# GpSimd takes the first span's guess of roots, choice of experts and places; units in another order

## The diff under test

VectorE no longer makes the guess of the first span's roots, the inputs of its exponentials, the one-hots and copies of its choice, the second weight, or its places; GpSimd makes them, one instruction after another, each waiting for the one before. VectorE keeps maxima, indices, the two sums and products with the counts. Five semaphores hand the work over. GpSimd writes a comparison of two tensors as a subtraction and a comparison with zero, and a fused instruction of VectorE as two. All eight strings of ORDER are replaced by permutations of them; two are shown.

```diff
@@ -59,14 +59,14 @@
 M_AT = (5, 21)
 
 ORDER = [
-    "SSSSSSSMSSSSSTSTSTTTSTTTSSTSSTSTSASAAMSSASTTSTSTSTTTAMTSTTSTSTSTSTASTTSTTSATSTSTSTTTAASTSTST",
...
-    "TSTTYTSTMAAYTSTSTTTSTSASTTTSTSASTYTTSTSAASTTSTTSTAMTTSTTSAAYTSTTSTSTTSTASTTTSAA",
...
+    "SSSSSSSMSSSSSTSSTTTSTTTTSTSSSTSTSSASAMSSAASTTSTSTSTTSTATSTTSTSTSTSTAMTTSTSTTSTSTSAATSTTTSTSTSSAA",
...
+    "TSTTYTTSAAMTSTTSTTSTSATTSSATSTYTTSTSTASTTSTTSATSTTSAAAMTTYTYTSTSTSTTAATSTTT",
...
 ]
 
 DISPATCH_AT = [73, 75, 77, 79, 81, 83, 84, 85, 86, 87, 88, 89, 90, 91, 92, 93]
@@ -374,7 +374,6 @@
         st_done = sem("st_done")
         mv_done = sem("mv_done")
         xn_done = [sem(f"xn_done{c}") for c in range(NCH)]
-        guess_done = sem("guess_done")
         roots_done = sem("roots_done")
         last_bias = sem("last_bias")
         rinv_done = sem("rinv_done")
@@ -426,6 +425,11 @@
         ex_ready = sem("ex_ready")
         ex_done = sem("ex_done")
         sel_done = sem("sel_done")
+        top_done = sem("top_done")
+        first_ex = sem("first_ex")
+        first_sel = sem("first_sel")
+        counts_done = sem("counts_done")
+        first_placed = sem("first_placed")
         rows_ready = sem("rows_ready")
         fw_in = sem("fw_in")
         fw_done = sem("fw_done")
@@ -735,7 +739,8 @@
 
             def dispatch(t, k):
                 if t in SPAN_STARTS and k == 0:
-                    pool.wait_ge(rows_ready, SPAN_STARTS[t] + 1)
+                    if SPAN_STARTS[t]:
+                        pool.wait_ge(rows_ready, SPAN_STARTS[t])
                     pool.wait_ge(u_done, SPANS[SPAN_STARTS[t]][1])
                     if SPAN_STARTS[t] == 2:
 
@@ -755,8 +760,13 @@
             def first_roots(piece):
 
                 v, t, dst = newton[:, 0:2, 0:TPB], newton[:, 2:4, 0:TPB], rstd[:, :, 0:TPB]
-                if piece == 1:
-                    pool.wait_ge(guess_done, 1)
+                if piece == 0:
+
+                    pool.wait_ge(mv_done, TT + TPB)
+                    after(pool.tensor_scalar(v[:, 0, :], mv[:, 0:TPB, 1], LN_EPS, None, ALU.add))
+                    after(pool.tensor_scalar(v[:, 1, :], mv[:, 0:TPB, 1], 1.0 + RMS_EPS, LN_EPS * RMS_EPS, ALU.mult, ALU.add))
+                    after(pool.tensor_scalar(dst.bitcast(I32), v.bitcast(I32), -0.5, float(0x5F3759DF), ALU.mult, ALU.add))
+                    return
                 after(pool.tensor_tensor(t, dst, dst, ALU.mult))
                 after(pool.tensor_tensor(t, t, v, ALU.mult))
                 after(pool.tensor_scalar(t, t, -0.5, 1.5, ALU.mult, ALU.add))
@@ -772,10 +782,71 @@
                 after(pool.tensor_tensor(t, rstd[:, 0, 0:TPB], rstd[:, 1, 0:TPB], ALU.mult))
                 pool.tensor_tensor(views(0)[0](RINV), t, newton[:, 1, 0:TPB], ALU.mult).then_inc(rinv_done, 1)
 
+            def first_choice(piece):
+
+                arr, arr3, arr8 = views(0)
+                r = slice(*SPANS[0])
+                urow = u_rows[:, r, :]
+                if piece == 0:
+                    pool.wait_ge(top_done, 1)
+                    ex = col(EXPS, 9)[:, r, :]
+                    after(pool.tensor_tensor(ex[:, :, 0:8], arr8(LG), wide_col(mx8[:, r, 0:1], E_NUM), ALU.subtract))
+                    after(pool.tensor_tensor(ex[:, :, 8:9], mx8[:, r, 1:2], mx8[:, r, 0:1], ALU.subtract))
+                    pool.sem_inc(first_ex, 1)
+                elif piece == 1:
+                    after(pool.tensor_copy(arr3(IDX1), ix8[:, r, 0:1]))
+                    after(pool.tensor_copy(arr3(IDX2), ix8[:, r, 1:2]))
+                elif piece == 2:
+                    eno = bass.AP(tensor=expert_no.tensor, offset=expert_no.offset,
+                                  ap=[list(expert_no.ap[0]), [0, TPB], [1, E_NUM]])
+                    for one, idx in ((ONE1, IDX1), (ONE2, IDX2)):
+                        after(pool.tensor_tensor(arr8(one), wide_col(arr3(idx), E_NUM), eno, ALU.subtract))
+                        after(pool.tensor_scalar(arr8(one), arr8(one), 0.0, None, ALU.is_equal))
+                elif piece == 3:
+                    pool.tensor_tensor(sel_b[:, 0:TPB * E_NUM].rearrange("p (t e) -> p t e", e=E_NUM),
+                                       arr8(ONE1), arr8(ONE2), ALU.add).then_inc(first_sel, 1)
+                else:
+                    for idx_i in (IDX1, IDX2):
+                        after(pool.tensor_scalar(arr(idx_i + 2), arr(idx_i), float(CAP), None, ALU.mult))
+                    after(pool.tensor_copy(urow[:, :, C + 2:C + 3], arr3(IDX1)))
+                    after(pool.tensor_copy(urow[:, :, C + 3:C + 4], token_no[:, r].rearrange("p (t a) -> p t a", a=1)))
+
+            def first_places(piece):
+
+                arr, arr3, arr8 = views(0)
+                r = slice(*SPANS[0])
+                if piece == 1:
+
+                    pool.wait_ge(counts_done, 1)
+                    after(pool.tensor_tensor(arr3(W2), col(EXPS, 9)[:, r, 8:9], arr3(W1), ALU.mult))
+                    after(pool.tensor_scalar(arr(O1), arr(POS1), float(CAP), None, ALU.is_ge))
+                    after(pool.tensor_scalar(arr(O2), arr(POS2), float(CAP), None, ALU.is_ge))
+                    after(pool.tensor_tensor(arr(BASE1), arr(BASE1), arr(POS1), ALU.add))
+                    after(pool.tensor_tensor(arr(BASE2), arr(BASE2), arr(POS2), ALU.add))
+                elif piece == 2:
+                    after(pool.tensor_tensor(arr(OVF), arr(O1), arr(O2), ALU.add))
+                    after(pool.tensor_scalar(arr(OVF), arr(OVF), 1.0, None, ALU.min))
+                    for n, (o, base) in enumerate(((O1, BASE1), (O2, BASE2))):
+                        after(pool.tensor_scalar(arr(o), arr(o), FAR, None, ALU.mult))
+                        after(pool.tensor_tensor(arr(o), arr(o), arr(base), ALU.add))
+                        after(pool.tensor_copy(slot_no[:, n, r], arr(o)))
+                else:
+                    after(pool.tensor_scalar(arr(O1), arr(OVF), 0.0, None, ALU.is_equal))
+                    urow = u_rows[:, r, :]
+                    for n, w_i in enumerate((W1, W2)):
+                        after(pool.tensor_tensor(urow[:, :, C + n:C + n + 1], arr3(O1), arr3(w_i), ALU.mult))
+                    pool.sem_inc(first_placed, 1)
+
             for what in PLAN:
                 kind = what[0]
-                if kind == "RS":
+                if kind == "CHOOSE":
+                    if what[1] == 0:
+                        first_choice(what[2])
+                elif kind == "POS":
                     if what[1] == 0 and what[2]:
+                        first_places(what[2])
+                elif kind == "RS":
+                    if what[1] == 0:
                         first_roots(what[2])
                 elif kind == "UB":
                     if what[1] == 0:
@@ -875,7 +946,7 @@
                 act.activation(part_f[i][c % 2][:, 1, :], qk_rest[i], ACT.Copy).then_inc(part_mid, 1)
 
             def token_exp(b):
-                act.wait_ge(ex_ready, b + 1)
+                act.wait_ge(ex_ready if b else first_ex, max(b, 1))
                 part = col(16, 9)[:, SPANS[b][0]:SPANS[b][1], :]
                 act.activation(part, part, ACT.Exp).then_inc(ex_done, 1)
 
@@ -1093,7 +1164,9 @@
                                        stop=True)
                 else:
 
-                    pe.wait_ge(sel_done, c + 1)
+                    pe.wait_ge(first_sel, 1)
+                    if c:
+                        pe.wait_ge(sel_done, c)
                     first, end = SPANS[c]
                     w = (end - first) * E_NUM
                     pe.matmul(ps_slot[:, slot, 0:w], below_b[:, :], sel_b[:, first * E_NUM:end * E_NUM],
@@ -1463,14 +1536,9 @@
                 n = SPANS[b][1] - SPANS[b][0]
                 v, t, dst = newton[:, 0:2, 0:n], newton[:, 2:4, 0:n], rstd[:, :, r]
                 if piece == 0:
-                    if b == 0:
-
-                        dve.wait_ge(part_lo, 2 * NCH)
                     dve.tensor_scalar(v[:, 0, :], mv[:, r, 1], LN_EPS, None, ALU.add)
                     after(dve.tensor_scalar(v[:, 1, :], mv[:, r, 1], 1.0 + RMS_EPS, LN_EPS * RMS_EPS, ALU.mult, ALU.add))
                     root_guess(dst, v)
-                    if b == 0:
-                        dve.sem_inc(guess_done, 1)
                 else:
                     root_step(dst, v, t)
 
@@ -1488,6 +1556,8 @@
                 n = SPANS[b][1] - SPANS[b][0]
                 dve.wait_ge(slot_full, k + 1)
                 if b == 0:
+
+                    dve.wait_ge(part_lo, 2 * NCH)
                     dve.wait_ge(rinv_done, 1)
                 logits = ps_slot[:, k % 2, 0:n * E_NUM]
                 if b >= 1:
@@ -1540,6 +1610,8 @@
                 for t in pieces_of(b, piece):
                     ins = dve.max_index(ix8[:, t, :], mx8[:, t, :], arr8(LG)[:, t - SPANS[b][0], :])
                 after(ins)
+                if b == 0 and piece == 1:
+                    dve.sem_inc(top_done, 1)
 
             def choose_experts(b, piece):
 
```

(26 more changed lines are left out.)

## What the kernel has to compute

```python
x = x + attn(_layernorm(x))                  # softmax((q k^T + bias) / sqrt(8)) v, causal, 16 heads
u = _layernorm(x)
probs = softmax(u @ Wr); w_topk, e_topk = top_k(probs, 2)
oh = one_hot(e_topk.reshape(-1), E)
pos = take_along_axis(cumsum(oh, axis=0) - 1, e_flat[:, None], axis=1)[:, 0]
keep = pos < CAPACITY
buf = zeros((E, CAPACITY, H)).at[e_flat, pos].set(repeat(u, 2), mode='drop')
h = _rms(buf, norm_w[:, None, :])
buf_out = (gelu(h @ Wg) * (h @ Wu)) @ Wd + buf
combined = u + sum of the two w_topk * buf_out[e, pos] * keep
fout = gelu(_rms(u, f_norm) @ fWg) * (_rms(u, f_norm) @ fWu) @ fWd + u
x = x + where(any of the two places >= CAPACITY, fout, combined)
```

## Baseline

| | us |
|---|---|
| median of 3 runs | 417.8 |
| the profiled execution | 413.8, its span 411.5 |
| PE busy | 372.1 (90%) |
| DVE (VectorE) busy | 313.7 (76%) |
| POOL (GpSimd) busy | 270.4 (66%) |
| ACT (ScalarE) busy | 219.6 (53%) |
| 203 to 213 us: PE / DVE / POOL busy | 8.31 / 9.20 / 5.93 |
| 229 to 250 us: PE / DVE / POOL busy | 18.83 / 17.84 / 13.29, granted TensorE clock 0.92 |
| 41 to 82 us: PE busy | 36.69 of 41 |
| 82 to 206 us: PE busy | 41.00 + 41.00 + 42.00 of 124 |
| 315 to 411 us: PE busy | 76.77 of 96 |

### Its profile

How to read it: one execution, slowest core, us unless ns; L and a number is a source line. 1 busy time by engine, 2 the same in 40 slices (tenths; PEclk the granted TensorE clock), 3 DMA queues, 4 the chain that set the end, 5 groups by cost and what they waited for, 6 DMA issues and landing times.

```text
span 411.5 us, 7210 instructions
## 1 busy us (share of the span) xinstructions
PE 372.1 (90%) x2494; PEld 182.3 (44%) x2494; DVE 313.7 (76%) x719; ACT 219.6 (53%) x428; POOL 270.4 (66%) x243
## 2 busy tenths in 40 slices
PE   8986789999999999999989989999987479999891
PEld 2432344445435435455534623543343355566540
DVE  3795898877887878888898799779668837757546
ACT  1660155776866866766867775675884303233120
POOL 8367067478758988667777765989851644666630
PEclk9998999999999999999999998999999979999996
DMA  9495494302734203982403300000650122232136
GB/s 233 107 302 140 94 198 80 69 2 51 145 80 79 42 2 58 284 219 50 71 3 57 63 2 1 9 18 20 216 158 8 47 77 49 80 102 73 46 121 217
DMA packets 31660, 37.75 MB, mean 92 GB/s; under 512 B 5829, under 2 KB 26117, under 8 KB 31301
## 3 DMA queue, kind: packets, MB, share of 16 engines
q1 hardware_dynamic: 25578, 30.19, 31.2%
q0 software_dynamic: 2240, 4.21, 3.3%
q10 hardware_dynamic: 3808, 2.92, 2.5%
HBM read 28.84 MB, written 12.75 MB: 101 GB/s over the span
## 4 chain that ended last, share of the span: by engine, by line
PE 72%; DVE 15%; DMA 4%; issue 3%; POOL 2%; ACT 2%; SPq 1%; DVEq 0%; POOLq 0%; ACTq 0%
PE ps_slot L1037 14%; PE ps_av L1160 13%; PE ps_st L1130 13%; PE ps_slot L1041 5%; DVE neg_max L1402 5%; PE ps_slot L1240 4%; PE ps_st L1230 3%; PE ps_st L981 3%; PE ps_st L1139 2%; PE ps_slot L1211 2%; PE ps_av L1232 2%; PE ps_st L1232 2%; PE ps_slot L1191 2%; DVE probs L1436 1%; DMA q_parts<-part_all 1%
## 5 line engine op out<-in xcount | busy, mean ns | idle before, releaser
L927 ACT ACTIVATE probs<-ps_st 128x512 f32<-128x512 f32 (+1 forms) x304 | 157.9, 577 | 85.6 <-PE ps_st L1130 83.4
L1402 DVE TENSOR_REDUCE neg_max<-ps_slot 128x1 f32<-128x640 f32 (+7 forms) x176 | 174.4, 1027 | 32.8 <-PE ps_slot L1041 30.2
L734 POOL TENSOR_TENSOR probs<-probs,f_all 128x960 f32<-128x960 f32 (+2 forms) x65 | 123.7, 1905 | 8.4 <-ACT probs L927 3.4
L1037 PE MATMUL ps_slot<-k_stack,q_stack 128*128 128x512 bf16 (+3 forms) x384 | 101.5, 331 | 9.4 <-DVE neg_max L1402 4.5
L1130 PE MATMUL ps_st<-q_stack,k_stack 128*128 128x512 bf16 (+3 forms) x384 | 96.3, 329 | 0.5 <-DMA q_stack<-max_rows 0.5
L1160 PE MATMUL ps_av<-probs,v_all 128*9 128x512 f32 (+3 forms) x768 | 76.0, 488 | 1.9 <-DVE probs L1436 1.8
L731 POOL TENSOR_SCALAR_AFFINE_SELECT probs<-probs 128x512 f32<-128x512 f32 x58 | 36.9, 637 | 54.7 <-ACT probs L927 54.4
L1041 PE MATMUL ps_slot<-b_all,flip_b 128*128 128x240 bf16 (+2 forms) x288 | 65.5, 253 | 0.0
L1037 PEld LDWEIGHTS ps_slot<-k_stack,q_stack 128*128 128x128 bf16 x384 | 35.0, 98 | 52.7 <-issue 13.7
L1130 PEld LDWEIGHTS ps_st<-q_stack,k_stack 128*128 128x128 bf16 x384 | 34.1, 99 | 41.1 <-ACT probs L927 25.0
L744 POOL DMA_INDIRECT slots<-token_rows,slot_no x32 | 35.2, 1099 | 25.0 <-DVEq L1615 11.3
(11 more groups left out here) (208 smaller groups left out, 421.6 us busy)
## 6 DMA issues: line engine op xcount, KB each, us to landing
q_stack<-q_parts SPq DMA_DIRECT2D x21, 192.0 KB
slots<-in_c_rows_dram SPq DMA_DIRECT2D x4, 528.0 KB, 10.2
parts<-in_c_rows_dram SPq DMA_DIRECT2D x4, 512.0 KB, 11.1
q_stack<-parts SPq DMA_DIRECT2D x4, 512.0 KB, 5.5
k_stack<-k_parts SPq DMA_DIRECT2D x14, 128.0 KB
probs<-slots SPq DMA_DIRECT2D x6, 264.0 KB, 3.2
f_all<-g_vec ACTq DMA_DIRECT2D x1, 1536.0 KB, 11.4
q_parts<-part_all SPq DMA_DIRECT2D x16, 96.0 KB, 3.7
```

Of the source, the lines that this page charges most:

```text
L734: pool.tensor_tensor(pr, pr, f_of[:, n % (H // HG), :, fo:fo + hi - lo], ALU.mult).then_inc(near_done, 1)
L927: act.activation(probs[:, u % PBUF, heads[0]:heads[-1] + 1, c0:512], src.rearrange("p (g c) -> p g c", g=len(heads)), ACT.Exp, scale=SCALE ...
L1037: pe.matmul(ps_slot[:, slot, o + lo:o + hi], q_stack[:, buf, t // MT, g, t % MT * P:(t % MT + 1) * P], k_stack[:, buf, lo // CW, g, 0:hi - ...
L1402: dve.tensor_reduce(neg_max[:, t // MT, heads[0]:heads[-1] + 1, t % MT], src, AX.X, ALU.max, negate=True).then_inc(slot_used, 1)
```

## A guess before measuring

TensorE was taken to bound the kernel while the first span is routed, its only stalls in the routing stretches behind VectorE; 3 us for waits and 1 us for the clock gave 417.8 - 4 = 413.8 us, range 409.5 to 418.0 us.

## Timing with the edit

Change in run time: -0.65%.

The changed kernel took 414.59 us (median of 20 runs, 410.46 to 416.52), the kernel before 417.73 us (median of 20). The ratio is 0.9935, 95% interval 0.991 to 0.9959: 0.65% or 2.7 us faster; the means of the 20 runs, 417.02 and 414.28 us, lie 2.7 us apart too, the two medians 3.1 us. All ratios here are of fast runs; one run of 424.26 us, with the new order alone, was slow and is left out of its ratio. The one profiled execution of before, 413.8 us at a mean granted clock of 0.974, was among its fastest (413.67 to 419.74), and that of the changed kernel, 415.8 us at 0.962, lies above its median; so the two spans are not compared, only waits and stages.

What follows compares the result with a forecast made beforehand.

Steps and rivals of the forecast that it cites:

- VectorE's waits: TensorE's three waits while the first span is routed, 3.8 us, two behind guess and choice; 3 us counted as gained.
- the term for the clock: Granted clock of 0.92 over 229 to 250 us costs up to 1.7 us; 1 us counted as gained.
- What holds VectorE: Instructions on 8 to 64 elements took 2.22, 1.76 and 2.21 us, each ending with GpSimd's multiply near the diagonal.
- gain a little delay, which the reordered units should cover: GpSimd's products come a little later behind its new instructions; the new order should cover this, no size given.
- its way to the other side: GpSimd's in-order queue makes products late; value matmuls stall some 0.3 us in each of 16 units: about 419 us.
- GpSimd's cost: About 32 added instructions waiting for one another, 0.3 us from start to start, about 10 us, where GpSimd idles.
- 11 forecast: Work removed from VectorE by the change: some 11 us.
- 1 us either way: From 41 to 82 us the new order can move the 4.3 us of idle time by about 1 us.

## Review

### Why the prediction came out on the right side, and where its sum failed

The forecast was 413.8 us in a range of 409.5 to 418.0 us, with the gain from VectorE's waits; measured were 414.59 us, 2.7 us faster where 4 us were forecast. The mechanism was right. One step of the sum missed, the waits that come in place of the old ones, and the term for the clock was off; that the total came so near is in part luck.

**The main cause.** The kernel gains because VectorE is freed of small instructions that GpSimd's multiply holds up, and because the new order of units gives GpSimd's longer queue room; neither brings anything without the other. The changed kernel takes 0.9935 of the time of the kernel before. With GpSimd's new part and the old order it was 1.0063 (0.28 to 0.98% slower), with the new order and the old engines 1.0032 (0.1% faster to 0.74% slower). The two parts alone would add up to 0.95% slower; together they are 0.65% faster, so some 1.6% or 6.7 us come from their meeting. With GpSimd's part, and the new order only at places 312 to 484 of the 604 in the order, where the first span is routed, the ratio was 0.9947; with the new order only outside of them, 1.0032. From 203 to 256 us, while the first span is routed, TensorE stood idle for 3.9 us before and 1.4 us after the change.

**What holds VectorE.** The prediction took the 1 to 2 us of instructions on 8 to 64 elements to be time behind GpSimd's multiply. That was right: with the multiply left out in those groups of heads, 2.22, 1.76, 2.21, 1.17 and 1.02 us became 0.17, 0.21, 0.17, 0.17 and 0.16 us. The Trainium skill, SBUF — State Buffer, section "Who interferes with whom", says that the two engines share a pair of ports, and that an instruction of VectorE in one of the two-port modes contends for it: whoever comes first has it for its whole instruction and the other blocks. By the same section an instruction of VectorE with two inputs in SBUF contends with one of GpSimd that reads SBUF. The traces agree: in the kernel before, the guess began at 207.62 us, just after the start of a product that ran from 207.58 to 209.81 us, and ended at 209.84 us. The same section says that tensor_reduce never contends on trn2. Here too the trace agrees: before, a sum over 64 elements on VectorE took 0.22 us at 246.19 us, while a product of 2.22 us ran from 245.62 us.

**The waits, 3 of 3.8 us forecast as gained.** The three waits for VectorE (1.7, 1.7 and 0.4 us) are gone. But TensorE now waits 1.2 us for the sum of one-hots and 2.6 us for products in the last groups, 3.8 us again in this one trace. This is the step that failed: the prediction let GpSimd's products "gain a little delay, which the reordered units should cover", and its sum had no price for waits on GpSimd. In part the step held. With the old order the products were late, 5.5 us in two waits, behind the chain of the roots and behind the places, and the kernel took 419.74 us in all (the prediction had this as its way to the other side, with 419 us, though as 0.3 us in each of 16 units); with the new order no product is late where the first span is routed. But the sum of the one-hots is late there with either order (1.4 us with the old one). And the end of the new order brings a wait of its own, which is not of GpSimd's new work: 2.1 us in the changed kernel, 2.2 us with the order alone, none with the new order only in the middle. In the changed kernel the late product stands behind a store of token rows that GpSimd makes from 288.78 to 289.78 us.

**Which part pays.** The prediction counted waits behind the guess and the choice, which is where they stand with the old order. Under the new order the longest, 2.5 us with the order alone, stands behind the places: with them back on VectorE, TensorE waits 2.5 us for it and the ratio is 1.0029; with the choice back, 1.9 us and 0.9977; with the guess back, no wait for VectorE where the first span is routed and 0.997. The last two intervals (0.9942 to 1.0013, 0.9931 to 1.0009) overlap that of the changed kernel, so only the places are settled.

**The clock, 1 us forecast.** From 229 to 250 us it rose from 0.92 to 1.00, as forecast, and with the choice back on VectorE, and a wait of 1.9 us with it, it was 0.92 there again. But it fell from 1.00 to 0.91 from 283 to 303 us, where the new waits stand: 20 x 0.09 = 1.8 us given back. Why it fell is not shown; with the guess back on VectorE the same wait of 2.1 us stood there at a clock of 1.00. Over whole executions the mean granted clock was 0.967 in the changed kernel and 0.965 to 0.968 in three groups of runs of the kernel before, so the term is about nought.

**GpSimd's cost** was sized well: 32 instructions and 10 us forecast; 243 to 275 instructions, and in the trace, from the first instruction of each piece to what follows it, 0.9 us for the guess, 3.0 + 1.4 us for the choice and 1.5 + 3.3 us for the places, 10.1 us. VectorE lost 12.4 us of busy time (11 forecast). From 41 to 82 us, where the new order was given 1 us either way, TensorE's idle time went from 4.3 to 3.9 us.

**What stays open.** The traces show which waits come and go, but their sum is about the same before and after (3.8 us each in the routing stretch and behind it), so they do not add up to 2.7 us. The two traces are not of like executions: the mean granted clock was 0.974 before and 0.962 after. In executions at 0.962 to 0.963 the kernel before took 417.5 to 420.3 us and the changed one 415.0 to 415.8 us; at 0.969 to 0.971 it was 414.5 to 415.8 and 413.4 to 414.4 us. So the gain stands at like clocks, but which waits make it up is not shown. The new order only in the middle has no late wait of 2 us and was not shown to be faster than the whole change (0.9947 against 0.9935, the intervals overlap), so what its ends bring stays open too. What else the new order does right isn't isolated: putting only the value matmuls about four places later took all waits for products away (5.5 us to none), TensorE then waited 2.5 us for VectorE and 1.1 us for ScalarE, and the kernel was 1.0103 of before; those waits are shorter than the ones that went, so they do not explain it.

### What to carry to other kernels

Where a tiny instruction on VectorE takes microseconds, lay GpSimd's timeline beside it: if both end together, move the instruction, or its place, out of the other's way. Work moved to an in-order engine can delay what stands behind it (here 5.5 us of waits for products came with the move alone), so an order that was fitted to the old loads must be fitted again; judge the move and the order together, and each alone to know what pays. Two traces can't carry a difference that is smaller than the spread of one kernel's executions (6 us here, for a gain of 2.7 us).

### What the runs showed of the hardware that was not expected

- A fused instruction and a cast on 8 elements are held behind GpSimd's product as well: 1.24 and 0.74 us against 0.15 and 0.16 us for the like instruction right behind (the order alone). GpSimd's mask of the diagonal held VectorE as well: 0.60 us in the same run, ending with the mask.
- The new instructions of GpSimd on 8 to 64 elements took 0.19 to 0.38 us in the changed kernel, with VectorE at its reductions: none of them was held for microseconds.
- Waits of TensorE of one length cost different clocks: after 2.44 us behind a product at 219 us the granted clock was 0.89 from 213 to 229 us (the move alone); after 2.52 us behind VectorE at 252 us it was 1.00 from 250 to 283 us (the places back on VectorE). From 283 to 303 us, with a wait of 2.1 us in it, it was 0.91 in the changed kernel and 1.00 with the guess back on VectorE.
